# Edge ranks from signs on ScalarE and one comparison on VectorE, and 56 small weight loads issued during the hops, in a graph network kernel

## The chip, the cores and the metric

One NeuronCore of a Trainium2 chip runs the whole program. The metric is the device time of one execution in microseconds (us). The kernel before has a median of 2892.84 us over 3 runs (2889.46 to 2898.82).

## The reference, cut to what matters

3125 nodes with 64 features, 53125 edges (50000 drawn, and one loop per node), sorted by their destination node, with a weight and three attributes each. Four graph layers run one after another:

```python
edge_index = jnp.stack([src, dst])
x = _layernorm(x + _L0_gnn_ref(x, src, dst))                      # 10 hops over edge counts, degree-normalised
x = _layernorm(x + _L1_gnn_ref(x, edge_index, edge_weight, eps))  # (1+eps) x + weighted sum over edges
x = _layernorm(x + _L2_gnn_ref(x, edge_index, edge_attr_3, ...))  # 3 attention layers: sigmoid gate per edge,
                                                                  # uses W_e1, b_e1, Wa1, ba1 with the attributes
x = _layernorm(x + _L3_gnn_ref(x, edge_index, edge_weight, theta_forward, theta_backward))
```

Every layer is a sum over edges, `segment_sum(f(x[src]), dst)`. The kernel turns the edges into dense matrices of 128 x 128 blocks, one pair (destination block, source block) of nodes at a time, and multiplies by them.

## The kernel before, in words

Nodes stand in B = 25 blocks of 128 (the last has 53). Edges stand in 416 tiles of 128. The stages are ordered, with a barrier of all engines between them:

**Reading the edges** (`edges_in`). The edges land as rows, VectorE splits each node number into block and place, and forms `key = 25 * destination block + source block` (L160). Key rows and block rows go to DRAM, and TensorE turns the fields into columns.

**Counting** (`count_edges`). One-hot matrices and scans give how many edges of each bucket (pair of blocks) come ahead of every tile, and for each destination block b the number `chunks[b]` of half-chunks of 13 tiles that hold its edges. Counted from the inputs (sorted by destination, some 17 tiles per block), the last tile of blocks 19 to 24 is 340, 356, 373, 390, 408 and 415, so these blocks need 27, 28, 29, 31, 32 and 32 half-chunks: tile 390 is the first one of the 31st.

**Ranking and sending** (`send_and_build`, the loop over `NCH` = 16 chunks of 26 tiles). To give each edge its slot, the kernel needs its rank among the edges of its own tile with the same key. SyncE broadcasts a chunk's keys to all partitions (L2095, two buffers), and in the first four chunks the block rows as well (L2091, one buffer, reloaded when L2151 has read it). VectorE compares the keys of a tile with each of its edges (`same`, L2154), masks with "later in the tile" (L2157), and TensorE sums over the partitions with a column of ones (L2323, 26 matmuls). VectorE adds the bucket's base, forms a slot number for each edge (L2161 to L2177, `g.index`), and GpSimd sends each tile's records to their slots in DRAM with one indirect DMA (L2123, 416 in all), in the order of tiles. After a half-chunk and six tiles it waits for that half-chunk's landing and counts `chunk_landed` up.

**Building** (the same function, the loop over `units`). VectorE starts it after its last chunk of ranks. For each destination block, in order, SyncE waits until `chunk_landed` has reached `chunks[b]`, and until VectorE has weighed block b-2 (`weighed`), then loads the block's records (L2108, two buffers). VectorE prepares them (`prepare`, first instruction L2201) and makes one-hot matrices in 7 units (L2233, L2239), TensorE transposes them and multiplies them into counts and weights (L2344 to L2365), and ScalarE and VectorE copy results out; ScalarE's queue stores them. ScalarE waits for all 16 chunks of ranks (`indexed`) first. A further wait, for all half-chunks, stands ahead of ScalarE's copies of the last two blocks.

**Hops** (`hop_layer`). Ten products with the counts held on chip, TensorE and VectorE alone. In the last hop SyncE loads the first 9 of the 25 rows of weight matrices (L2414) into memory that comes free.

**Weighted layer** (`weighted_layer`, `row_sweeps` with `first`). VectorE first normalises the features in five groups (`norm`, which at q = 0 also clears the tile `raw`, L2782). TensorE takes the rows of weights in pairs (L2603). SyncE issues the 56 small loads of attention weights into `raw` (`raw_loads`, L2755 and L2758), then the remaining 16 rows (L2577), each when the slot that it goes to has been used; VectorE clears the diagonal of each row as it lands (L2647). After row 9, `more_vector` makes the attention tables out of `raw` (L2828 on).

**Attention** and the **last layer** follow. The last layer squares a tile of features per chunk into a small tile (L3502) and reduces it (L3595).

## Time and profile before

| | us |
|---|---|
| median of 3 runs | 2892.84 |
| the profiled execution, its own time | 2893.68 |
| its span | 2890.9 |
| TensorE busy | 2420.0 (84%) |
| VectorE busy | 2009.9 (70%) |
| ScalarE busy | 846.5 (29%) |
| GpSimd busy | 591.8 (20%) |
| mean granted clock of TensorE | 0.917 |

The busy shares are means over stages with different limits. A stage's limit is read from the table of stretches, and from the timeline where one instruction waits for another. Start times are counted from the start of the span. An engine's next instruction can start before the former has ended in the profile, so a start-to-start distance is often shorter than the duration shown.

### The profile page before, as it was taken

What the parts mean: (1) busy time and instruction counts of PE and PEld (TensorE: products, weight loads), DVE (VectorE), ACT (ScalarE), POOL (GpSimd) and SP (SyncE); (2) the same over time, 40 slices, a digit from 0 to 9 for tenths busy, and PEclk for the clock granted to TensorE, in tenths of its full rate; (3) what the DMA queues carried; (4) which work ended last, traced back from release to release, by engine and by line L of the source; (5) the groups of instructions that cost most, each with busy time, mean ns of one, the idle gap of its engine ahead of it and who ended that gap; (6) DMA issues with size and microseconds to landing.
All of it is one profiled execution on the core that took longest, in us unless ns stands there. A gap on an engine that the chain in (4) does not pass through costs nothing. (4 is left out here: it accounts for less than half of the span.)

```text
span 2890.9 us, 85185 instructions
## 1 busy us (share of the span) xinstructions
PE 2420.0 (84%) x31941; PEld 2169.1 (75%) x31942; DVE 2009.9 (70%) x5233; ACT 846.5 (29%) x2461; POOL 591.8 (20%) x1022
## 2 busy tenths in 40 slices
PE   1011888887999999977999999899998999977997
PEld 1011888886999999943899998899997999973443
DVE  6788999998434444352888888788887898973002
ACT  1000788786000000000433333333333333330001
POOL 0377777770000000000011112111111010010000
PEclk7555899999999999998899999999999999998998
DMA  1743666665000000265333334333332333319665
GB/s 52 216 166 111 204 224 222 222 225 188 2 2 2 2 2 2 106 248 253 128 116 134 112 128 176 109 134 110 130 133 82 135 134 134 133 55 404 291 254 202
DMA packets 119592, 410.66 MB, mean 142 GB/s; under 512 B 33180, under 2 KB 58584, under 8 KB 96984
## 3 DMA queue, kind: packets, MB, share of 16 engines
q1 hardware_dynamic: 49266, 314.32, 29.0%
q10 hardware_dynamic: 56806, 92.10, 8.9%
q0 software_dynamic: 13312, 1.30, 0.6%
q8 instruction: 151, 2.47, 0.4%
q14 instruction: 57, 0.47, 0.1%
HBM read 313.86 MB, written 93.79 MB: 141 GB/s over the span
## 5 line engine op out<-in xcount | busy, mean ns | idle before, releaser
L3004 PE MATMUL e_z_ps<-e_weighted_hot,e_edge 128*128 128x128 f32 x3900 | 553.7, 284 | 29.9 <-PE e_edge_ps L2990 14.9
L3207 DVE TENSOR_SCALAR e_weighted_hot<-iota_free,att_dst_loc,e_attention 128x128 f32<-128x128 f32 x1950 | 563.8, 351 | 0.8 <-ACT e_attention L3082 0.7
L2984 PE MATMUL e_edge_ps<-e_node_parts,e_hot_in 128*128 128x128 bf16 (+1 forms) x5850 | 539.2, 220 | 11.2 <-POOLq L3173 10.3
L3004 PEld LDWEIGHTS e_z_ps<-e_weighted_hot,e_edge 128*128 128x128 f32 x3900 | 479.3, 193 | 41.3 <-issue 22.9
L2987 PE MATMUL e_edge_ps<-e_node_parts,e_hot_in 128*128 (+1 forms) x5850 | 489.7, 193 | 0.0
L2123 POOL DMA_INDIRECT bucket_slots<-sent_rec,sent_index x416 | 408.7, 982 | 229.9 <-issue 124.3
L2984 PEld LDWEIGHTS e_edge_ps<-e_node_parts,e_hot_in 128*128 128x128 bf16 x5850 | 395.0, 99 | 21.6 <-POOLq L3173 11.7
L3079 ACT COPY e_edge<-e_edge_ps 128x256 f32<-128x256 f32 (+1 forms) x525 | 187.6, 357 | 716.8 <-DVE e_scored L3194 643.3
L2987 PEld LDWEIGHTS e_edge_ps<-e_node_parts,e_hot_in 128*128 128x128 bf16 x5850 | 356.5, 98 | 0.0
L3194 DVE SCALAR_TENSOR_TENSOR e_scored<-e_edge_ps,att_wa 128x256 f32<-128x256 f32 (+1 forms) x525 | 211.0, 402 | 79.4 <-PE e_edge_ps L2990 70.7
L2499 DVE TENSOR_REDUCE fast_hop_total<-chip_hop_ps 128x320 f32<-128x960 f32 x50 | 57.9, 1157 | 297.9 <-PE chip_hop_ps L2430 297.9
L3199 DVE TENSOR_REDUCE e_logit<-e_scored 128x4 f32<-128x256 f32 (+1 forms) x525 | 210.4, 401 | 46.8
L2430 PE MATMUL chip_hop_ps<-fast_parts_even,first_rows 128*128 128x192 bf16 x2250 | 195.0, 251 | 24.7 <-DVE fast_parts_even L2448 12.7
L2430 PEld LDWEIGHTS chip_hop_ps<-fast_parts_even,first_rows 128*128 128x128 bf16 x2250 | 191.6, 100 | 28.0 <-issue 15.2
L3080 ACT ACTIVATE e_edge<-e_edge_ps 128x256 f32<-128x256 f32 (+1 forms) x525 | 196.6, 374 | 0.0
L2990 PE MATMUL e_edge_ps<-att_w_attr,e_attr_in 128*128 128x128 bf16 x1950 | 195.7, 220 | 0.0
L2233 DVE TENSOR_TENSOR build_hots<-build_held_ps,build_recs 128x1024 bf16<-128x1024 f32 x150 | 182.5, 1216 | 14.7 <-PE build_weight_ps L2365 14.5
L2365 PE MATMUL build_weight_ps<-build_src_w,build_dst_f 128*128 128x128 f32 x1200 | 185.1, 301 | 4.3 <-ACT build_dst_f L2288 3.6
L2430 PE MATMUL chip_hop_ps<-fast_parts_odd,first_rows 128*128 128x192 bf16 x2250 | 186.4, 246 | 0.0
L2430 PEld LDWEIGHTS chip_hop_ps<-fast_parts_odd,first_rows 128*128 128x128 bf16 x2250 | 185.7, 98 | 0.0
L3147 POOL TENSOR_TENSOR e_newton<-e_inv 128x2 f32<-128x2 f32 (+1 forms) x117 | 23.0, 196 | 776.0 <-DVE e_inv L3240 760.8
L2724 ACT ACTIVATE setup_root<-setup_var 128x5 f32<-128x5 f32 x5 | 1.0, 208 | 564.0 <-DVE setup_var L2791 564.0
(347 smaller groups left out, 3621.6 us busy)
## 6 DMA issues: line engine op xcount, KB each, us to landing
e_hot_in<-hot_rows SPq DMA_DIRECT2D x75, 1664.0 KB, 6.5
last_rows<-weight_rows SPq DMA_DIRECT2D x32, 1600.0 KB, 16.1
first_rows<-weight_rows SPq DMA_DIRECT2D x25, 1600.0 KB, 20.2
hot_rows<-build_hot_out ACTq DMA_DIRECT2D x150, 256.0 KB
weight_rows<-build_w_out ACTq DMA_DIRECT2D x150, 256.0 KB
last_early_rows<-weight_rows SPq DMA_DIRECT2D x21, 1600.0 KB, 17.5
send_keys<-key_rows SPq DMA_DIRECT2D x16, 1664.0 KB, 6.8
e_attr_in<-attr_cols SPq DMA_DIRECT2D x75, 224.0 KB, 6.9
```

The costliest lines, as they stand in the source:

```text
L2123: nc.gpsimd.indirect_dma_start(out=g.bucket_slots[:, :], out_offset=bass.IndirectOffsetOnAxis(ap=g.index[:, c:c + 1], axis=0), in_=g.rec[: ...
L2365: mm = nc.tensor.matmul(weight_ps[:, u % 2, to * P:(to + 1) * P], dst_at(b, of)[:, t, :], src_at(b, of)[:, t, :], start=(k == 0), stop=(k ...
L2430: mm = nc.tensor.matmul(ps[:, place(m + (p + q) % 2 * 8)], counts.at(q * G + m, k * P, (k + 1) * P), parts[p][:, k, :, :].rearrange("p t d ...
L2984: nc.tensor.matmul(place[:, D:3 * D], hot_at(r, 0, j), of(j if j < B else b, k, slice(D, 3 * D)), start=(t % 2 == 0 and k == 0), stop=Fals ...
L2987: nc.tensor.matmul(place[:, D:2 * D], hot_at(r, 1, j), of(b, k, slice(0, D)), start=False, stop=False, skip_group_check=True)
L2990: mm = nc.tensor.matmul(edge_ps[:, s, t, 0:2 * D], attr_in[:, r, q * P:(q + 1) * P], w.attr[:, t, l, :], start=False, stop=(t % 2 == 1), s ...
L3004: mm = nc.tensor.matmul(z_ps[:, r, 0:P], edge[:, q, t, :], weighted[:, q, t, :], start=(q == 0 and t == 0), stop=(4 * q + t == J - 1))
L3079: nc.scalar.copy(edge[:, q, 0:k, 0:D], edge_ps[:, s, 0:k, 2 * D:3 * D])
L3080: nc.scalar.activation(edge[:, q, 0:k, D:2 * D], edge_ps[:, s, 0:k, 0:D], ACT.Relu).then_inc(edge_done, 1)
L3194: nc.vector.scalar_tensor_tensor(out=scored[:, s, 0:k, :], in0=edge_ps[:, s, 0:k, D:2 * D], scalar=0.0, in1=w.wa2[:, l, :].unsqueeze(1).br ...
L3199: nc.vector.tensor_reduce(logit[:, q, 0:k], scored[:, s, 0:k, :], AX.X, ALU.add).then_inc(scored_done, 1)
L3207: ins = nc.vector.tensor_scalar(weighted[:, q, t, :], g.iota_free[:, :], w.dst_loc[:, bass.ds(tile, 1)], att[:, q, t:t + 1], ALU.is_equal, ...
```

## The change

Two edits, and what they need. In the ranks, with `place = 128 * key + p` for the edge on partition p, a tile's rank is half the sum of the signs of (place of the edge asked for - place of each edge) plus 63.5, less the number of edges with a smaller key. The sign comes from 26 ScalarE activations per chunk with a bias column, the smaller keys from one VectorE comparison, and TensorE sums both with two matmuls per tile into one column. The key rows in DRAM now hold places. `same`, its mask and the column of ones are gone.

```diff
@@ edges_in
-            ).then_inc(split, 1)
+            ).then_inc(split if prefix else own, 1)
+            if not prefix:
+                dve.wait_ge(own, 9)
+                nc.vector.scalar_tensor_tensor(out=key_f[:, :, :], in0=key_f[:, :, :], scalar=float(P),
+                                               in1=g.iota_free[0:R, :].unsqueeze(1).broadcast_to([R, NG, P]),
+                                               op0=ALU.mult, op1=ALU.add).then_inc(split, 1)
@@ send_and_build, SyncE
-                since(sp, same_ready, q - 1)
+                since(sp, lower_ready, q - 1)
+                since(sp, order_ready, q - 1)
@@ VectorE
+            nc.vector.tensor_scalar(s.negative[:, :], key_col, -float(P), g.iota_part[:, 0:1], ALU.mult, ALU.subtract).then_inc(places_ready, 1)
+            nc.vector.tensor_scalar(next_key, key_col, float(P), float(P), ALU.mult, ALU.add).then_inc(places_ready, 1)
...
-                nc.vector.tensor_tensor(s.same[:, h, :, :], s.keys[:, h, :].rearrange("p (t e) -> p t e", e=P),
-                                        key_col[:, cols].unsqueeze(2).broadcast_to([P, C2, P]), ALU.is_equal).then_inc(same_ready, 1)
-                dve.wait_ge(same_ready, q + 1)
-                nc.vector.tensor_tensor(s.same[:, h, :, :], s.same[:, h, :, :], later.unsqueeze(1).broadcast_to([P, C2, P]),
-                                        ALU.mult).then_inc(ranked, 1)
+                dve.wait_ge(places_ready, 2)
+                nc.vector.tensor_tensor(s.lower[:, h, :, :], s.keys[:, h, :].rearrange("p (t e) -> p t e", e=P),
+                                        next_key[:, cols].unsqueeze(2).broadcast_to([P, C2, P]), ALU.is_ge).then_inc(lower_ready, 1)
...
-                nc.vector.tensor_tensor(s.place_i[:, 0, :]..., s.base[:, :]..., look_ps[h][:, :, CH * B:CH * B + CH], ALU.add)
+                nc.vector.scalar_tensor_tensor(out=s.place_i[:, 0, :]..., in0=look_ps[h][:, :, CH * B:CH * B + CH],
+                                               scalar=(P - 1) / 2.0, in1=s.base[:, :]..., op0=ALU.add, op1=ALU.add)
@@ ScalarE, ahead of its wait for all ranks
+            act.wait_ge(places_ready, 2)
+            for q in range(NCH):
+                act.wait_ge(keys_in[q % 2], q // 2 * 16 + 16)
+                since(act, looked, q - 1)
+                for j in range(C2):
+                    sign = nc.scalar.activation(s.order[:, q % 2, j, :], s.keys[:, q % 2, j * P:(j + 1) * P], ACT.Sign,
+                                                bias=s.negative[:, q * C2 + j:q * C2 + j + 1])
+                sign.then_inc(order_ready, 1)
@@ TensorE
-                pe.wait_ge(ranked, q + 1)
+                pe.wait_ge(lower_ready, q + 1)
+                pe.wait_ge(order_ready, q + 1)
                 for j in range(C2):
                     at = CH * B + j % CH
-                    mm = nc.tensor.matmul(look_ps[h][:, j // CH, at:at + 1], s.same[:, h, j, :], s.ones[:, :], start=True, stop=True)
+                    nc.tensor.matmul(look_ps[h][:, j // CH, at:at + 1], s.lower[:, h, j, :], s.count[:, 0:1], start=True, stop=False)
+                    mm = nc.tensor.matmul(look_ps[h][:, j // CH, at:at + 1], s.order[:, h, j, :], s.count[:, 1:2], start=False, stop=True)
@@ hop_layer: SyncE, first in the stage; VectorE, right behind its first sem_inc
+            g.raw.loads(sp)
+            nc.vector.memset(g.raw.raw[:, :, :], 0.0).then_inc(g.raw.zeroed, 1)
@@ row_sweeps, SyncE; norm, VectorE
-                if first and n == ring:
-                    first.raw_loads(sp)
-        if q == 0:
-            nc.vector.memset(self.raw[:, :, :], 0.0).then_inc(self.zeroed, 1)
@@ last layer, ScalarE (and VectorE's reduction reads the same place)
-                nc.scalar.activation(squares[:, n % 2, 0:count, :], z[:, blocks_of(c), :], ACT.Square).then_inc(squared, 1)
+                nc.scalar.activation(scaled[1][:, blocks_of(c), :], z[:, blocks_of(c), :], ACT.Square).then_inc(squared, 1)
```

`g.raw.loads` is the former `raw_loads`, word for word (a wait for the cleared tile, then 56 DMAs), now of a class of its own whose tile lives from the hops to the end; the tile `squares` that made room for it is gone.

## Rows read from the trace of the kernel before

**Rows 1.** Stretches: busy us of PE, PEld, DVE, ACT, POOL; clock; DMA share; GB/s

```profile
83.00:284.90 201.90, 26.70 (x832) 24.60 (x832) 170.07 (x190) 0.00 (x0) 134.87 (x135) 0.50 0.57 176
284.90:707.00 422.10, 361.74 (x4725) 339.59 (x4725) 394.91 (x708) 340.21 (x625) 273.85 (x282) 0.92 0.65 220
...
1254.50:1373.00 118.50, 83.98 (x409) 34.77 (x409) 48.91 (x124) 5.04 (x13) 0.00 (x0) 0.87 0.60 245
```

**Rows 2.** Scatters of L2123, all, then the 409th and the 416th (timeline: start, us)

```profile
L2123 POOL DMA_INDIRECT bucket_slots<-sent_rec,sent_index x416: 971/972/2745, 108.5 to 643.4; - x139
...
634.41 0.97 POOL L2123 DMA_INDIRECT bucket_slots<-sent_rec,sent_index  x1 [0.30 <-issue]
...
643.38 0.97 POOL L2123 DMA_INDIRECT bucket_slots<-sent_rec,sent_index  x1 [0.30 <-issue]
```

**Rows 3.** Timeline of VectorE: first instruction of blocks 0, 22 and 24

```profile
286.64 0.21 DVE L2201 COPY build_held_ps<-build_recs 128x26 f32<-128x26 f32 x1
...
653.21 0.20 DVE L2201 COPY build_held_ps<-build_recs 128x26 f32<-128x26 f32 x1
...
684.82 0.20 DVE L2201 COPY build_held_ps<-build_recs 128x26 f32<-128x26 f32 x1
```

**Rows 4.** DMA issues: KB of each, us to landing

```profile
att_w_table<-in_L_gnn_W_node_dram ACTq DMA_DIRECT2D x1, 48.0 KB, 2.3
...
send_keys<-key_rows SPq DMA_DIRECT2D x16, 1664.0 KB, 6.8
```

**Rows 5.** Timeline of chunk 0 of the ranks, then of the third pair of loads

```profile
97.20 3.62 DVE L2154 TENSOR_TENSOR send_same_key<-send_keys,build_weight_ps 128x3328 bf16<-128x3328 f32 x1 [1.92 <-DMA send_keys<-key_rows]
...
104.53 0.85 PE L2323 MATMUL build_turn_ps<-send_ones,send_same_key 128*128 128x1 bf16 x26 [8.33 <-DVE send_same_key L2157]
...
108.53 2.75 POOL L2123 DMA_INDIRECT bucket_slots<-sent_rec,sent_index  x1 [102.78 <-DVE sent_index L2177]
...
110.25 1.70 SPq L2091 DMA_DIRECT2D send_blks<-blk_rows  x4
...
124.51 3.62 DVE L2154 TENSOR_TENSOR send_same_key<-send_keys,build_weight_ps 128x3328 bf16<-128x3328 f32 x1 [1.05 <-DMA send_keys<-key_rows]
```

**Rows 6.** Timeline of chunk 4 of the ranks, and the start of chunk 5

```profile
150.75 3.62 DVE L2154 TENSOR_TENSOR send_same_key<-send_keys,build_weight_ps 128x3328 bf16<-128x3328 f32 x1
...
154.40 3.62 DVE L2157 TENSOR_TENSOR send_same_key<-send_same_key,build_weight_ps 128x3328 bf16<-128x3328 bf16 x1
...
161.96 3.62 DVE L2154 TENSOR_TENSOR send_same_key<-send_keys,build_weight_ps 128x3328 bf16<-128x3328 f32 x1
```

**Rows 7.** Groups of ScalarE by form: busy us, mean ns

```profile
L3082 ACT ACTIVATE e_attention<-e_logit,att_ba 128x4 f32<-128x4 f32 x450 | 134.0, 298 | 0.0
...
L3506 ACT ACTIVATE last_end_root<-last_end_var 128x4 f32<-128x4 f32 x5 | 0.9, 188 | 0.0
```

**Rows 8.** Timeline of ScalarE, two activations in a row

```profile
1505.27 0.28 ACT L3080 ACTIVATE e_edge<-e_edge_ps 128x128 f32<-128x128 f32 x1
1505.44 0.30 ACT L3082 ACTIVATE e_attention<-e_logit,att_ba 128x2 f32<-128x2 f32 x1
```

**Rows 9.** Timeline of the key rows' step in `edges_in`

```profile
26.71 0.69 DVE L160 SCALAR_TENSOR_TENSOR key_f<-dst_blk_f,src_blk_f 104x512 f32<-104x512 f32 x1
```

**Rows 10.** Stretch of the build in which the clock fell (columns of rows 1)

```profile
307.00:311.00 4.00, 3.48 (x30) 3.29 (x30) 3.51 (x5) 2.52 (x7) 2.92 (x3) 0.54 0.73 250
```

**Rows 11.** Timeline where the weighted layer starts

```profile
1255.24 0.38 DVE L2782 MEMSET setup_raw<- 128x384 f32 x1
1255.65 0.49 DVE L2785 TENSOR_TENSOR hop_hs<-hop_hs,fast_x 128x320 f32<-128x320 f32 x1
...
1262.72 7.43 PE L2603 MATMUL by_weight_acc<-first_rows,fast_x 128*64 128x128 f32 x28 [11.02 <-DVE first_rows L2647]
...
1274.53 44.69 SPq L2577 DMA_DIRECT2D first_rows<-weight_rows  x16
```

**Rows 12.** Stretch of row loads (columns of rows 1)

```profile
1281.00:1345.00 64.00, 50.47 (x242) 19.11 (x240) 14.89 (x48) 0.00 (x0) 0.00 (x0) 0.92 0.99 418
```

More of the change, by code:

```diff
@@ L1973, in __init__ @@
         self.hot_t = sb("hot_turned", [P, 4, C2 * P], BF16)
-        self.same = sb("same_key", [P, 2, C2, P], BF16)
-        self.ones = sb("ones", [P, 1], BF16)
+        self.lower = sb("lower_key", [P, 2, C2, P], BF16)
+        self.order = sb("order_of_edges", [P, 2, C2, P], BF16)
+        self.count = sb("rank_columns", [P, 2], BF16)
+        self.negative = sb("negative_place", [P, T])
         self.off = sb("no_edge", [P, T])
@@ L2031, in send_and_build @@
         look_ps = [turn_ps.bitcast(F32), count_ps]
-        key_col, later = weight_ps[:, 0, 0:T], weight_ps[:, 1, 0:P]
+        next_key, key_col = weight_ps[:, 0, 0:T], weight_ps[:, 1, 0:T]
         iota = held_ps[:, 0:P]
@@ L2040, in send_and_build @@
         hot_ready = sem("send_hot_ready")
-        same_ready = sem("same_key_ready")
-        ranked = sem("ranked")
+        lower_ready = sem("lower_keys_ready")
+        order_ready = sem("order_ready")
+        places_ready = sem("places_ready")
         looked = sem("looked")
@@ L2133, in _ @@
             nc.vector.memset(g.x[:, B - 1, :], 0.0).then_inc(x_zeroed, 1)
-            nc.vector.tensor_scalar(later, g.iota_free[:, :], g.iota_part[:, 0:1], None, ALU.is_gt).then_inc(own, 1)
-            nc.vector.memset(s.ones[:, :], 1.0)
+            nc.vector.memset(s.count[:, 0:1], -1.0)
+            nc.vector.memset(s.count[:, 1:2], 0.5).then_inc(own, 1)
             nc.vector.scalar_tensor_tensor(out=key_col, in0=g.dst_blk[:, :], scalar=float(B), in1=g.src_blk[:, :],
@@ L2166, in _ @@
                 dve.wait_ge(steps_done, q * NS + 3)
-                nc.vector.tensor_tensor(s.place_i[:, 0, :].rearrange("p (k t) -> p k t", k=2), s.base[:, :].rearrange("p (k t) -> p k t", k=2),
-                                        look_ps[h][:, :, CH * B:CH * B + CH], ALU.add).then_inc(taken, 1)
+                nc.vector.scalar_tensor_tensor(out=s.place_i[:, 0, :].rearrange("p (k t) -> p k t", k=2),
+                                               in0=look_ps[h][:, :, CH * B:CH * B + CH], scalar=(P - 1) / 2.0,
+                                               in1=s.base[:, :].rearrange("p (k t) -> p k t", k=2),
+                                               op0=ALU.add, op1=ALU.add).then_inc(taken, 1)
                 dve.wait_ge(taken, q + 1)
@@ L2679, in __init__, with loads @@
         self.dst_loc = sb("dst_loc", [P, S.fast_tiles])
+class RawWeights:
+    def __init__(self, nc, g, S, ctx, right):
+        self.g, self.S = g, S
+        self.raw = right("setup_raw", [P, S.layers, P])
+        self.zeroed = ctx.enter_context(semaphore(nc, "setup_zeroed"))
+        self.raw_in = ctx.enter_context(semaphore(nc, "setup_raw_in"))
+    def loads(self, sp):
+        g, raw, L = self.g, self.raw, self.S.layers
+        sp.wait_ge(self.zeroed, 1)
+        for j in range(4):
+            for cols, of, bias in ((slice(0, D), g.W_e1, g.b_e1), (slice(D, P), g.Wa1[:, 2 * D:2 * D + 3, :], g.ba1)):
+                sp.dma_start(raw[32 * j:32 * j + 3, :, cols], bias.unsqueeze(0).broadcast_to([3, L, D])).then_inc(self.raw_in, 16)
+                for c in range(6):
+                    at = 32 * j + 3 + 3 * c
+                    sp.dma_start(raw[at:at + 3, :, cols], of.rearrange("l e d -> e l d")).then_inc(self.raw_in, 16)
 class FirstSteps:
@@ L2691, in __init__ @@
         self.squares = sb("squares", [P, S.blocks, D])
-        self.raw = sb("raw", [P, L, P])
+        self.raw, self.raw_in = g.raw.raw, g.raw.raw_in
         self.split = sb("split", [P, 3, L, P], BF16)
@@ L2701, in __init__ @@
         self.recs = sb("recs", [P, S.fast_tiles, S.fast_rec])
-        self.zeroed = sem("zeroed")
-        self.raw_in = sem("raw_in")
         self.eps_in = sem("eps_in")
@@ L2748, in load_records @@
                       g.bucket_slots[:, :].rearrange("(p t) f -> p (t f)", p=P)).then_inc(self.recs_in, 16)
-    def raw_loads(self, sp):
-        g, raw, L = self.g, self.raw, self.S.layers
-        sp.wait_ge(self.zeroed, 1)
-        for j in range(4):
-            for cols, of, bias in ((slice(0, D), g.W_e1, g.b_e1), (slice(D, P), g.Wa1[:, 2 * D:2 * D + 3, :], g.ba1)):
-                sp.dma_start(raw[32 * j:32 * j + 3, :, cols], bias.unsqueeze(0).broadcast_to([3, L, D])).then_inc(self.raw_in, 16)
-                for c in range(6):
-                    at = 32 * j + 3 + 3 * c
-                    sp.dma_start(raw[at:at + 3, :, cols], of.rearrange("l e d -> e l d")).then_inc(self.raw_in, 16)
     def turn_weights(self, pe, bank):
@@ L3352, in last_layer_by_rows @@
         part = sb("part", [P, 2, 8, D])
-        squares = sb("squares", [P, 2, 4, D])
         w_inv2 = sb("w_inv_squared", [P, B])
@@ L3594, in _ @@
                 dve.wait_ge(squared, n + 1)
-                step(nc.vector.tensor_reduce(end_var[:, m], squares[:, n % 2, 0:size, :], AX.X, ALU.add))
+                step(nc.vector.tensor_reduce(end_var[:, m], scaled[1][:, m, :], AX.X, ALU.add))
                 nc.vector.tensor_scalar(end_var[:, m], end_var[:, m], 1.0 / D, S.eps, ALU.mult, ALU.add).then_inc(end_var_ready, 1)
@@ L3692, in by_bucket @@
                 g.w_inv = right("fast_w_inv", [P, B])
+                g.raw = RawWeights(nc, g, S, ctx, right)
                 hop_layer(nc, g, S)
```

1 line of the change is left out of this document (removed).

## The prediction

> **What bounds the kernel now.** I read the table of stretches first. The ranks (83 to 284.9 us) are VectorE's: 170 of 202 us busy, ScalarE idle. The build (284.9 to 707) is VectorE's too, 395 of 422 us. The weighted layer (1254.5 to 1373) has no engine near its span [rows 1]; from 1281 to 1345 its DMA share is 0.99 at 418 GB/s, so there the row loads bound it [rows 12].
>
> Then I asked what else runs through ranks and build. GpSimd's 416 scatters go from 108.5 to 643.4 us [rows 2]: (643.38 - 634.41) / 7 = 1.28 us each, one after another, across both stages. The build of block b must wait for its half-chunks, which come off that line at 13 x 1.28 = 16.6 us each. A second clock therefore runs beside VectorE's, and the slack between them is what a faster rank stage can win.
>
> **That slack.** VectorE starts block 0 at 286.64, block 22 at 653.21 and block 24 at 684.82 [rows 3]: (684.82 - 286.64) / 24 = 16.6 us a block, the last two at 15.8. Block 22 needs half-chunk 31, counted up after the 409th scatter, at 634.41 + 0.97 = 635.4 [rows 2]. Its records (78 KB) then take an issue of 0.3 and a landing, for which I take the 2.3 us of a 48 KB load [rows 4]: 638.0. So block 22 has 653.2 - 638.0 = 15.2 us of slack, the least of all: for block 21 the count is two half-chunks (33 us) earlier and the start one block earlier, and for blocks 23 and 24 the last scatter ends at 644.4, landed and loaded by some 650 against starts at about 669 and 685. However early the build begins, block 22 can't start before 638.0, as long as the scatters begin when they do now.
>
> **The ranks.** Each chunk loses the mask on VectorE, whose start-to-start price is 154.40 - 150.75 = 3.65 us [rows 6], and gains 26 more matmuls, 0.85 us by the row of 26 [rows 5]. A chunk from the fourth on takes 161.96 - 150.75 = 11.2 us [rows 6]; it would take 11.2 - 3.65 + 0.85 = 8.4, if the signs keep up.
>
> Signs: 26 per chunk of 128 x 128 with a bias column. A 128 x 128 activation takes 0.28 us, and the next one starts 0.17 after it [rows 8]. A bias column costs extra: 298 ns for 128 x 4 with one (att_ba), 188 without [rows 7], so 0.11 more. That gives 0.28 us start to start, 26 x 0.28 = 7.3 us, to 0.30 (a reading of memory where these rows read PSUM); bounds are 26 x 0.20 = 5.2 (the column free) and 26 x 0.40 = 10.4 (no overlap). I take 7.7, near the first. It is under 8.4, and ScalarE works a chunk ahead of VectorE on the second key buffer, so VectorE's chain sets the pace. The key buffer is given back by the later reader: two chunks need 7.7 + 6.8 (a load of keys [rows 4]) + 0.5 of issue = 15.0 us, against 16.8, so that holds too.
>
> The Trainium skill, "ScalarE: Activation LUTs", section "What ACT_TABLE_LOAD costs", speaks against the cheap reading: an ACTIVATE with a pointer bias takes about 280 ns + 0.833 ns per element, 387 ns here, and back-to-back ones overlap by 93 ns. By it the estimate is 26 x 0.294 = 7.6 us for a chunk, against 5.2 with the column free; the rows just named agree.
>
> In the first four chunks loads set the pace. Block rows and keys are asked for when L2151 has read the last ones, and the keys land 124.51 - 110.25 = 14.3 us later [rows 5]. The later work there waits for the signs, now behind the landing: 7.7 + 1.7 (52 matmuls) in place of 3.65 + 3.65 + 0.85. That is 1.3 us more per latency, some 2 us at chunk 4, which then starts at about 153. Twelve chunks of 8.4 end at 254, and the build begins near 256 in place of 286.6. By VectorE's clock alone that would be 31 us gained. But 256 + 22 x 16.6 = 621 for block 22 is well before 638, so the scatters decide. VectorE will wait at L2201 of blocks from about the 18th on, longest ahead of block 22.
>
> **The start of the scatters** is thus what counts, and it gets later. Chunk 0: the keys land at 97.2 and the matmuls start at 104.53 [rows 5]; now the signs end at 97.2 + 7.7 = 104.9 and the second 26 matmuls add 0.85: +1.3 us (bounds -1.2 and +4.0 by the two prices of a sign). Ahead of that, the product that makes places out of keys costs one more 0.69 [rows 9] before anything is stored or turned: +0.7. Four small operations in the setup of the ranks lie under the wait for block rows: nothing. So the scatters move by +2.0.
>
> Blocks 22 to 24 now follow a pause of TensorE. Its granted clock can be at 1.2 GHz then, as it was at 0.54 of full speed in 307 to 311, where it was busy 3.5 of 4 us [rows 10] and so late for VectorE. I allow +1.0 (bounds 0 and 3: a block of 16.6 against the 15.8 of the last two, once and, rounded up, three times). Build: 15.2 - 2.0 - 1.0 = 12.2 us gained.
>
> **The 56 loads.** In the weighted layer they hold SyncE up to 1274.53, when it first asks for row 9. The first pair of rows is used up when the 28 matmuls from 1262.72 end, at 1270.15 [rows 11]. Without the loads ahead, the request goes out 4.4 us sooner. From there to 1345 the DMA engines are full [rows 12], so each landing comes as much sooner; TensorE, 50 of 64 us busy, keeps up, and what is late next is still the last row. The clearing of `raw` leaves the head of VectorE's chain, 1255.65 - 1255.24 = 0.4 us [rows 11]. The records that `more_vector` waits for come from ScalarE's queue at the old time; if that wait now holds row 10, there are some 5 us of room before the last rows feel it. Together 4.8; I take 4.5 (bounds 1 and 5). In the hops, the issue (18.9 us here, from the clearing's end at 1255.6 to 1274.53, 0.34 a load) lies on an idle SyncE, whose next duty is 500 us later. The clearing goes ahead of the first scales there, under ScalarE's table load: 0 to 0.4, taken as 0.2. The squares of the last layer go to another place at the same size: nothing.
>
> **Sum.** 12.2 + 4.5 - 0.2 = 16.5 us off the profiled execution's 2893.7 (span 2890.9 and 2.8 around it): 2877.2. That execution lay 0.8 above the median of 2892.84, so against the median: 2876.4.
>
> **Rivals.**
> (a) The scatters don't hold the build, because their pace isn't fixed or the count comes sooner: all 31 us of the rank stage arrive. For it: no wait for records shows in the trace of before. Against: 1.28 us apiece throughout, with VectorE's load at 84% or 94%. Time: 2893 - 31 - 4.5 + 1 = 2858.
> (b) The moved loads win nothing, because `more_vector`'s wait for the records, or the first pair of rows alone in flight, gives the 4.4 us back. Against: the queue is full from 1281. Time: 2892.8 - 12.2 = 2881.
> (c) The low clock after the pause stays for the three last blocks and costs 3 us in each: 9 in place of 1. For it: the four slow microseconds of [rows 10] came in the middle of a busy build. Against: that stretch was short. Time: 2884.
> (d) Slower: signs don't overlap. At 0.40 us each a chunk takes 10.4; chunk 4 starts at about 162, the build at 162 + 12 x 10.4 + 3 = 290, and block 24 at 290 + 398 = 688, 3 us later than now; with the 4.5 of the loads that is no change. From 0.42 us on it is slower: at 0.50 us, 13 a chunk, chunk 4 at 170, the build at 329, +42: 2931. For it: no activation with a bias column stands twice in a row in the trace. Against: every other pair of activations overlaps [rows 8].
>
> **How the numbers follow.** Forecast 0.74, (a) 0.06, (b) 0.09, (c) 0.06, (d) 0.05. The forecast's own range, from the bounds (scatters -0.5 to +4.7, clock 0 to 3, loads 1 to 5), is 2871 to 2885; a few us of noise (the runs of before spread over 9) give 2868 to 2886, which takes (b) and (c) in and leaves (a) and (d) out. A measurement tells about 0.3% from no change, 8.7 us, here below 2884.2. Faster: 0.87; same: 0.09, from (c), part of (d) and the weak ends of both terms; slower: 0.04.
>
> **What would show it.** L2201's group gets waits for the records' DMA, about 16 us ahead of block 22, which starts at 640 +- 2. The first scatter starts at 110.5, the last near 645.4, at the same 1.28. The rank stage ends near 254, signs stand 0.28 to 0.30 apart. Row 9 is asked for 4.8 us sooner after the weighted layer's start than now, near 1257 on the span's clock (1274.5 - 12.2 - 4.8). I am wrong if the build ends some 30 us sooner than at 707, or less than 7 us sooner, or if the scatters' pace moves.

## The result and the profile after

The changed kernel takes 2870.19 us (median of 4 runs, 2866.22 to 2871.62) against 2891.79 for the kernel before in the same session: ratio 0.9919, 95% interval 0.9899 to 0.9939, 21.6 us off. The forecast was 2876.4 with a range of 2868 to 2886. The measured time lies in it, 6 us lower. As the traces and the experiments show, the miss is a sum of errors of both signs.

The page of the profiled execution after (busy us of each engine, then the busy share of two engines in 40 slices, in tenths):

```profile
PE 2425.3 (85%) x32357; PEld 2177.7 (76%) x32358; DVE 1953.9 (68%) x5220; ACT 969.4 (34%) x2877; POOL 594.0 (21%) x1022
...
DVE  5578999978444444343888887888886998972002
ACT  1397878865000000001443333333333333320001
```

ScalarE's 123 us more and VectorE's 56 us less are the signs and the mask; in the third slice of 71.6 us, the ranks, ScalarE is now 0.9 busy and VectorE 0.7. This execution took 2866.22 us, the lowest of its four, where that of before lay near its median; so the two traces differ by 27.5 us, 6 more than the medians. The table adds up the traces. Its stages are cut where one instruction of both kernels starts: the first of block 24, the first of the weighted layer, and the first `e_z_ps` matmul behind it.

| stretch | before | after | difference | foreseen |
|---|---|---|---|---|
| start to block 24 | 684.82 | 666.79 | -18.0 | -12.2 |
| block 24 to weighted layer | 569.9 | 561.2 | -8.7 | +0.2 |
| weighted layer | 120.0 | 118.0 | -2.0 | -4.5 |
| the rest | 1516.1 | 1517.2 | +1.1 | 0 |
| span | 2890.9 | 2863.2 | -27.7 | -16.5 |

**The head of the ranks.** Timeline of the kernel after, chunk 0 (start, us, instruction, then in brackets the idle time before it and who ended it), which answers to [rows 5] and [rows 2]:

```profile
97.94 7.70 ACT L2298 ACTIVATE send_order_of_edges<-send_keys,send_negative_place 128x128 bf16<-128x128 f32 x26 [35.70 <-DMA send_keys<-key_rows]
...
105.79 0.16 PE L2343 MATMUL build_turn_ps<-send_rank_columns,send_lower_key 128*128 128x1 bf16 x1 [8.98 <-ACT send_order_of_edges L2298]
...
110.47 2.75 POOL L2132 DMA_INDIRECT bucket_slots<-sent_rec,sent_index  x1 [104.71 <-DVE sent_index L2188]
...
254.07 0.21 DVE L2212 COPY build_held_ps<-build_recs 128x26 f32<-128x26 f32 x1
```

26 signs take 7.70 us, TensorE waits for them, the scatters start at 110.5 in place of 108.5, and block 0 starts at 254.1 in place of 286.6 [rows 3]. The stretches of the ranks and of the rest of the build (columns of [rows 1]) show who does the work now:

```profile
83.00:251.50 168.50, 37.70 (x1248) 35.73 (x1248) 112.67 (x174) 122.65 (x416) 108.13 (x107) 0.50 0.68 211
251.50:689.30 437.80, 361.68 (x4725) 339.44 (x4725) 396.07 (x709) 340.30 (x625) 301.09 (x310) 0.90 0.63 212
```

The rank stage is 168.5 us in place of 201.9. The build behind it has VectorE at the same work, 396 us, in a longer stretch, 437.8 in place of 422.1 us: most of the difference is VectorE's wait for records. The timeline of blocks 22 to 24, their loads and the scatters shows it:

```profile
629.08 0.97 POOL L2132 DMA_INDIRECT bucket_slots<-sent_rec,sent_index  x1 [0.30 <-issue]
...
631.25 0.32 SPq L2117 DMA_DIRECT2D build_recs<-bucket_slots  x1
...
633.24 0.20 DVE L2212 COPY build_held_ps<-build_recs 128x26 f32<-128x26 f32 x1 [14.12 <-DMA build_recs<-bucket_slots]
...
636.83 0.97 POOL L2132 DMA_INDIRECT bucket_slots<-sent_rec,sent_index  x1 [0.30 <-issue]
...
645.77 0.97 POOL L2132 DMA_INDIRECT bucket_slots<-sent_rec,sent_index  x1 [0.30 <-issue]
...
650.98 0.21 DVE L2212 COPY build_held_ps<-build_recs 128x26 f32<-128x26 f32 x1 [0.69 <-DMA build_recs<-bucket_slots]
...
666.79 0.20 DVE L2212 COPY build_held_ps<-build_recs 128x26 f32<-128x26 f32 x1
```

The scatter at 629.08 is the 403rd, the last of the half-chunk that block 22 needs, 636.83 the 409th and 645.77 the last. Block 22's load is asked for at 631.25, 1.2 us after the 403rd ended, not after the 409th. The load for block 23 goes out at 648.47, behind the last scatter, and VectorE waits for it once more, 0.69 us. Blocks 1 to 21 start without a wait.

**The weighted layer** (timeline of the kernel after), which answers to [rows 11]:

```profile
1227.96 0.19 DVE L2662 COPY by_weight_fold<-ident 64x64 f32<-64x64 f32 x1 [0.32 <-PEq L2395]
...
1243.46 24.06 SPq L2598 DMA_DIRECT2D first_rows<-weight_rows  x10
...
1247.42 0.47 ACTq L2785 DMA_DIRECT2D setup_recs<-bucket_slots  x1
...
1269.37 0.75 DVE L2842 COPY att_dst_loc<-setup_recs 128x650 f32<-128x650 f32 x1 [15.96 <-DMA setup_recs<-bucket_slots]
...
1280.40 3.26 PE L2624 MATMUL by_weight_acc<-first_rows,fast_x 128*64 128x128 f32 x10 [14.11 <-DVE first_rows L2668]
```

The same three places in the kernel before, whose stage starts at 1254.71:

```profile
1274.61 0.45 ACTq L2747 DMA_DIRECT2D setup_recs<-bucket_slots  x1
...
1289.08 0.76 DVE L2816 COPY att_dst_loc<-setup_recs 128x650 f32<-128x650 f32 x1
...
1299.88 1.55 PE L2603 MATMUL by_weight_acc<-first_rows,fast_x 128*64 128x128 f32 x6 [6.87 <-DVE first_rows L2647]
```

Row 9 is asked for 15.5 us after the stage's start in place of 19.8: 4.3 us sooner, where 4.8 were foreseen. The records are asked for on ScalarE's queue as late as before (19.5 us after the start, 19.9 before), but they land 22 us after that request and not 14. VectorE waits 16 us for them, with row 10's clearing queued behind. TensorE, idle for 14.1 us in place of 6.9, gets row 10 at 1280.4, 52.4 us after the start of the stage (45.2 before).

### The profile page after: what moved, and what is told of

Its sections match the earlier page's. It is cut to its first block and busy times, and to the rows that moved or that the text cites. A ratio compares the mean times of both kernels' runs of the same rounds, so it can differ in the third digit from the quotient of the medians.

```text
span 2863.2 us, 86480 instructions
## 1 busy us (share of the span) xinstructions
PE 2425.3 (85%) x32357; PEld 2177.7 (76%) x32358; DVE 1953.9 (68%) x5220; ACT 969.4 (34%) x2877; POOL 594.0 (21%) x1022
## 5 line engine op out<-in xcount | busy, mean ns | idle before, releaser
L3010 PE MATMUL e_edge_ps<-e_node_parts,e_hot_in 128*128 128x128 bf16 (+1 forms) x5850 | 541.8, 220 | 11.6 <-POOLq L3199 10.4
L3010 PEld LDWEIGHTS e_edge_ps<-e_node_parts,e_hot_in 128*128 128x128 bf16 x5850 | 396.1, 99 | 22.1 <-POOLq L3199 11.7
L2522 DVE TENSOR_REDUCE fast_hop_total<-chip_hop_ps 128x320 f32<-128x960 f32 x50 | 57.9, 1158 | 289.2 <-PE chip_hop_ps L2452 289.2
L2452 PE MATMUL chip_hop_ps<-fast_parts_even,first_rows 128*128 128x192 bf16 x2250 | 188.3, 247 | 22.7 <-DVE fast_parts_even L2470 13.2
```

The source lines that it names most:

```text
L2452: mm = nc.tensor.matmul(ps[:, place(m + (p + q) % 2 * 8)], counts.at(q * G + m, k * P, (k + 1) * P), parts[p][:, k, :, :].rearrange("p t d ...
L3010: nc.tensor.matmul(place[:, D:3 * D], hot_at(r, 0, j), of(j if j < B else b, k, slice(D, 3 * D)), start=(t % 2 == 0 and k == 0), stop=Fals ...
```

## The experiments

The kernel before, run beside them, had medians of 2892.62 (26 runs, with the first four experiments), 2891.56 (7, with the next four) and 2890.82 (19, with the last four). The body of the hop loop is two hops of five steps each, and it runs five times, so TensorE goes back to its start four times. A step takes 10.3 us from one of VectorE's reductions to the next (L2499 before, L2522 after), also from the first hop of the body to the second; only the four steps that hold a way back to the start, a "turn", take longer. "Turns" below is what these four take above 10.3 us each, in sum.

**Each edit alone.** The first kernel is the changed one with the 56 loads and the clearing put back into the weighted layer:

```diff
-            g.raw.loads(sp)                  # SyncE, in the hops
+                if first and n == ring:
+                    first.raw_loads(sp)      # SyncE, in the weighted layer
```

> Only the edit of the ranks; the 56 loads stay in the weighted layer. Theory (the scatters hold the build, and the length of TensorE's program decides how much the hop loop's four turns cost): block 24 starts 18 us sooner than before, at 667, the four turns cost 10 us beyond a normal step as in the changed kernel (before: 19), together some 26 us sooner at the end of the hops; the weighted layer keeps its 120 us. Execution 2867 to 2872. Rival (the hops got faster because of the moved loads or by chance): the turns cost 19 us again, execution near 2876.

2867.94 us (2867.34 to 2871.87, 5 runs), ratio 0.9920 [0.9903, 0.9938]. Block 24 starts at 667.1, turns 10.4, weighted layer 120.1 us as before.

The second is the kernel before with the loads alone moved:

> Only the 56 loads moved; ranks as before. Theory: the build ends as before, the hop turns cost 19 us as before since TensorE's program is the same up to there, and the weighted layer is 2 us shorter: 2890, no change that can be told. Rival (the loads in the hops make them faster): turns at 10 us, execution near 2881. Rival (the 4.8 us of the prediction arrive in full where the scatters don't matter): 2888.

2893.70 us (2881.65 to 2903.17, 12 runs), ratio 1.0006 [0.9990, 1.0021]. Block 24 at 684.6, turns 18.9, weighted layer 118.1 us. The ranks bring the whole gain, the shorter hops included; the loads take 1.9 us off their stage and nothing that the total shows.

Even these 1.9 us aren't always there. The weighted layer takes 120.0 to 120.4 us in the four traces without the moved loads (the kernel before, as it is, with 32 matmuls and with the scatters held back, both below, and the first kernel of this section). Of the eight with the moved loads and with ScalarE's queue as it was, five show 117.7 to 118.1, but three show 120.3 to 120.4 (the later count, the slowed ranks and the 32 matmuls in the changed kernel, all below). The records land 14.4 to 15.7 us after their request in the first four, 21.3 to 23.0 in the five and 23.9 to 24.0 in the three. The kernel with the later count:

```profile
1250.41 0.48 ACTq L2785 DMA_DIRECT2D setup_recs<-bucket_slots  x1
...
1274.45 0.75 DVE L2842 COPY att_dst_loc<-setup_recs 128x650 f32<-128x650 f32 x1 [18.35 <-DMA setup_recs<-bucket_slots]
```

That the row loads, now asked for ahead of the records, are what delays them is argued from the order of the requests and from this split of the traces.

**The turns of the hop loop.** No edit touches the hops, and they became 8.7 us shorter with the ranks' edit. What differs ahead of them on TensorE is the number of instructions. So 32 one-column matmuls on idle operands went to the head of the ranks in the kernel before, and 96 in the changed one:

```diff
         def _(pe):
+            for c in range(32):
+                nc.tensor.matmul(look_ps[0][0:B, 0, 0:1], g.src_hot[:, c, :], g.src_hot[:, c, 0:1], start=True, stop=True)
             for q in range(NCH):
```

> The kernel before, with 32 matmuls of one column more at the start of TensorE's part of the ranks, where it waits for block rows anyway. They compute nothing that is used. 64 more instruction records shift TensorE's program as the change's 832 do, modulo 256. Theory (the place of the hop loop in the program decides the price of its turns): turns at 10 us in place of 19, execution 2882 to 2885. Rival (the turns differ for another reason, such as the sheer length or the moved loads): turns at 19, execution as before, within 1 us.

2883.36 us (2878.62 to 2890.01, 11 runs), ratio 0.9971 [0.9960, 0.9982]: work that nobody needs made the kernel 9 us faster. Turns 9.4 us, where the kernel before has 18.8.

> The changed kernel with 96 matmuls of one column more at the same place, 192 records, which with the change's 832 make 1024, a shift of nothing modulo 256. Theory (place of the loop): turns at 19 us again, execution 2878 to 2880. Rival (another reason): turns at 10, execution 2870.

2882.26 us (2879.48 to 2883.86, 8 runs), ratio 0.9962 [0.9950, 0.9974], 12 us slower than the changed kernel. Turns 26.2 us, more than the 19 expected, and the time is 2 us above what was expected.

> The changed kernel with 32 one-column matmuls at the head of the ranks in TensorE's program, the number that took the turns of the hop loop from 19 to 9 us over their step in the kernel before. They run on an idle engine. If only where the loop lies in TensorE's program sets the price of its four turns, this point is one more of that curve: it may be anything from 9 to 26 us, most likely between the 10 of 0 added and the 26 of 96 added, and the hops' length changes by just that. If matmuls at that place help by what they do (clock, order), it is 9 or less.

One run, 2875.97 us; turns 13.0 us. That is no more than other kernels with the changed ranks show (9.4 to 13.1), so this point doesn't tell an offset of 144 from one of 80 in the table below. The time lies above all four of the changed kernel; its trace has 2 to 3 us more up to block 24, in the turns and in the weighted layer.

The traces say what happens at a turn. Kernel before, first three turns:

```profile
820.53 1.16 DVE L2499 TENSOR_REDUCE fast_hop_total<-chip_hop_ps 128x320 f32<-128x960 f32 x1 [5.49 <-PE chip_hop_ps L2430]
...
822.55 2.89 PE L2430 MATMUL chip_hop_ps<-fast_parts_even,first_rows 128*128 128x192 bf16 x18 [2.13 <-DVE fast_hop_total L2499]
825.83 9.38 PE L2430 MATMUL chip_hop_ps<-fast_parts_even,first_rows 128*128 128x192 bf16 x110 [0.39 <-issue]
...
929.92 1.65 PE L2430 MATMUL chip_hop_ps<-fast_parts_even,first_rows 128*128 128x192 bf16 x18 [2.15 <-DVE fast_hop_total L2499]
933.09 12.12 PE L2430 MATMUL chip_hop_ps<-fast_parts_even,first_rows 128*128 128x192 bf16 x145 [1.52 <-issue]
...
1037.11 2.43 PE L2430 MATMUL chip_hop_ps<-fast_parts_even,first_rows 128*128 128x192 bf16 x18 [2.22 <-issue]
1040.40 11.83 PE L2430 MATMUL chip_hop_ps<-fast_parts_even,first_rows 128*128 128x192 bf16 x117 [0.86 <-issue]
```

Kernel after:

```profile
802.48 1.16 DVE L2522 TENSOR_REDUCE fast_hop_total<-chip_hop_ps 128x320 f32<-128x960 f32 x1 [5.49 <-PE chip_hop_ps L2452]
...
804.77 10.72 PE L2452 MATMUL chip_hop_ps<-fast_parts_even,first_rows 128*128 128x192 bf16 x128 [2.40 <-issue]
```

The changed kernel with 96 idle matmuls:

```profile
805.58 0.98 PE L2454 MATMUL chip_hop_ps<-fast_parts_even,first_rows 128*128 128x192 bf16 x10 [2.23 <-DVE fast_hop_total L2524]
...
808.38 12.41 PE L2454 MATMUL chip_hop_ps<-fast_parts_even,first_rows 128*128 128x192 bf16 x118 [1.81 <-issue]
```

```profile
q8 instruction: 150, 2.46, 0.4%
```

Nothing else uses the DMA engines there, so stretches with a DMA share show its packets. Kernel before, first turn (columns of [rows 1]):

```profile
819.90:821.00 1.10, 0.53 (x7) 0.30 (x4) 0.47 (x1) 0.00 (x0) 0.00 (x0) 1.00 0.06 15
821.00:823.00 2.00, 0.45 (x4) 0.46 (x5) 1.90 (x4) 0.00 (x0) 0.00 (x0) 0.94 0.00 0
823.00:824.50 1.50, 1.50 (x12) 1.43 (x10) 1.40 (x4) 0.00 (x0) 0.00 (x0) 0.50 0.06 11
824.50:827.00 2.50, 2.11 (x19) 1.85 (x18) 0.82 (x2) 0.00 (x0) 0.00 (x0) 0.67 0.00 0
```

One packet ends at 820.92, 1.6 us before TensorE goes on at 822.55; the next ends at 824.44, 1.4 us before it goes on at 825.83. The packets' times in the traces of all 14 kernels repeat this: TensorE goes on 1.6 to 1.9 us after the end of a packet at all 56 turns, and 1.2 to 1.5 us after one at the end of all 13 second halts.

The Trainium skill, "Runtime: NRT & Kernel Launch", section "Instruction fetch mechanics", states that instructions are refilled in 16 KiB blocks of 256, and that a taken branch whose target is outside the two-page window forces a fetch before the engine can go on. The trace agrees: its packets have 16 KB, and one stands ahead of each restart. The place of the second halt agrees too. Of the instructions that the engine's program shows, the changed ranks add 16 x 26 weight loads and as many matmuls, and one wait for each of 16 chunks: 848. With 96 idle matmuls and their weight loads it is 1040, which is four blocks of 256 and 16 instructions. So the loop should begin at the same place of a block as before, but 16 instructions, or 8 matmuls with their weight loads, later; and the halt comes after 10 in place of 18. By the same count the offsets and the turns are:

| kernel | instructions added, less whole blocks | turns, us |
|---|---|---|
| before; loads alone; scatters held back (below) | 0 | 18.8; 18.9; 16.4 |
| changed, 96 matmuls | 16 | 26.2 |
| before, 32 matmuls | 64 | 9.4 |
| changed (as it is, ranks alone, and the six kernels below without added matmuls, whose TensorE program is the same or a few waits longer) | 80 | 9.4 to 13.1 |
| changed, 32 matmuls | 144 | 13.0 |

Second halts occur only in the kernels of the first two rows. That what stands ahead of the loop sets the price of its turns is shown by the added matmuls, which cut it in one kernel and raised it in the other. That the halts are waits for instruction packets is read from the times above; the profile names no releaser for them.

The clock adds a part that differs from turn to turn. Stretches of the kernel before in its first and third turn, and of the kernel with the later count in its first:

```profile
822.50:825.80 3.30, 2.89 (x18) 2.59 (x19) 2.69 (x6) 0.00 (x0) 0.00 (x0) 0.54 0.03 5
...
1040.30:1044.00 3.70, 3.60 (x23) 3.42 (x23) 0.00 (x0) 0.00 (x0) 0.00 (x0) 0.50 0.02 4
...
804.80:808.00 3.20, 3.18 (x26) 3.10 (x27) 2.65 (x6) 0.00 (x0) 0.00 (x0) 0.66 0.02 5
```

In the first turn of the kernel before, 18 matmuls took 2.89 us at 0.54 of full speed, near the lower of the two levels; in its second, at full clock, 1.65 us. That cost nothing, since the halt behind them was 0.39 us in place of 1.52: the two turns take 14.5 and 14.3 us. In the third turn the clock was at 0.50 behind the second halt, and the turn took 16.5 us. In the eight kernels at offset 80 a turn takes 12.5 to 13.2 us at full clock (in the kernel after, all four do), and 14.2 to 14.5 where the clock fell, which it did once or twice in four of these traces. So the place costs some 1.5 us a turn at full clock, 6 us in all, and most of what is left of the 8.7 us between the two traces is the clock. In the mean of the traces, the turns are 18.1 us at offset 0 (three) and 11.1 us at offset 80 (eight): 7 us. Behind which turn the clock falls, no run here explains.

**When is a half-chunk counted?** The changed kernel waits for a landing nine tiles into the next half-chunk and not five:

```diff
-                    if c % CH == 5 and c >= CH:
+                    if c % CH == 9 and c >= CH:
```

> The changed kernel with each half-chunk counted after nine tiles more of scatters in GpSimd's program instead of five. Theory (GpSimd's queue takes its waits and counts some four scatters ahead of the scatter that the profile shows running, so the count comes 5.5 us sooner than read from the scatters): the records of block 22 are asked for 4 x 1.28 = 5.1 us later, at 636.4 instead of 631.3, still ahead of the start of the 413th scatter (641.9); block 22 starts at 638.4, block 23 at 655 instead of 651, the build ends 4 to 5 us later, execution 2874 to 2875. Rival (the count is held by the landing of the half-chunk, not by the place in the program): asked at 631.3 as now, 2870.

2870.75 us (2868.35 to 2872.24, 4 runs), ratio 0.9922 [0.9906, 0.9939]: the expected 4 to 5 us didn't come, and the rival stated there is what happened. The timeline of this kernel, the 403rd scatter and the load of block 22:

```profile
628.88 0.97 POOL L2132 DMA_INDIRECT bucket_slots<-sent_rec,sent_index  x1 [0.31 <-issue]
...
631.05 0.32 SPq L2117 DMA_DIRECT2D build_recs<-bucket_slots  x1
```

With the count placed four scatters (5.1 us) further on, the load still goes out 1.2 us after the half-chunk's last scatter. The count stands behind the 413th scatter in this kernel's program, and yet it comes while the rows show the 404th, nine scatters or some 11 us earlier. So GpSimd's program must be ahead of the scatters that the rows show, and wait at the count already when the half-chunk lands. The landing is what decides; in the changed kernel it let the load go 5.6 us before the 409th scatter starts (636.83 less 631.25).

**Are the scatters the bound, and how much room is there?** Eight clearings of an unused buffer hold the first scatter back, in the kernel before and in the changed one:

```diff
                 pool.wait_ge(indexed, q + 1)
+                for k in range(8 if q == 0 else 0):
+                    nc.gpsimd.memset(g.w_out[:, :, :], 0.0).then_inc(held_back, 1)
+                    pool.wait_ge(held_back, k + 1)
```

> The kernel before, with eight clearings of an unused buffer on GpSimd, one after the other, ahead of its first scatter: some 10 to 11 us by an estimate from 8 x 1.3 us (1536 numbers at about the pace of the 1536 a row takes elsewhere). Theory (the scatters' landing sets when blocks 22 and 23 may start, and in the kernel before it has 20 us to spare): the last scatter moves by the delay, blocks 22 to 24 start where they did (653, 669, 685), and the time stays within 2 us of before. Rival (scatters share something with the build, so that a later end costs in any case): blocks 22 to 24 move by some of it and the time grows by 3 us or more.

2892.55 us (2885.99 to 2897.82, 10 runs), ratio 1.0005 [0.9994, 1.0016]. The last scatter starts 11.1 us later, at 654.5, and no wait for records appears; the profiled execution, the fastest of the ten, even starts block 24 at 680.5.

> The changed kernel with the same eight clearings ahead of its first scatter. Theory (the scatters are the bound there): block 22 starts as much later as the scatters do, about 10 us after 633, block 24 at about 677, and the time grows by 10 us, to 2880. Rival (VectorE or the issue sets the build's end and the waits at block 22 only fill idle time): 0 to 5 us.

2882.03 us (2874.3 to 2885.62, 10 runs), ratio 0.9962 [0.9950, 0.9975], 11.8 us slower than the changed kernel. The last scatter starts 10.9 us later, and the timeline has blocks 22 and 24 11.1 and 11.3 us later:

```profile
644.33 0.20 DVE L2216 COPY build_held_ps<-build_recs 128x26 f32<-128x26 f32 x1 [13.38 <-DMA build_recs<-bucket_slots]
...
678.06 0.20 DVE L2216 COPY build_held_ps<-build_recs 128x26 f32<-128x26 f32 x1
```

A delay of 11 us costs nothing before and 11 us after: the bound has moved from VectorE to the scatters.

The other side of the same reading, VectorE slowed in the ranks:

```diff
+                if q >= 4:
+                    nc.vector.memset(g.w_out[:, :, 0:384], 0.0)
                 dve.wait_ge(keys_in[h], q // 2 * 16 + 16)
```

> The changed kernel with one more clearing on VectorE in each chunk of the ranks from the fifth on (1152 numbers, about 1 us each, some 12 us in all). Theory (blocks 22 and 23 wait for the scatters, and VectorE has 14 us to spare there): the rank stage ends and block 0 starts some 12 us later, at 266, the wait ahead of block 22 shrinks from 14 to about 2 us, block 24 starts at 667 as before, and the time stays at 2868 to 2871. Rival (the rank stage's VectorE time still counts in part): block 24 and the time are later by 3 us or more.

2868.82 us (2867.76 to 2873.74, 4 runs), ratio 0.9924 [0.9902, 0.9946]. Block 0 starts at 267.0, 13 us later, and block 24 at 667.1, as without it (666.8). The wait ahead of block 22 has shrunk:

```profile
634.91 0.21 DVE L2214 COPY build_held_ps<-build_recs 128x26 f32<-128x26 f32 x1 [4.47 <-DMA build_recs<-bucket_slots]
```

It is 4.5 us and not the 2 expected, since the load went out at 632.91, 2.5 us after the half-chunk's last scatter had ended (1.2 in the changed kernel). So 13 of the 33 us won in the rank stage aren't needed.

**The scatters' start.** In chunk 0, the first half-chunk's matmuls, slots and scatters go ahead of the second half's signs:

```diff
+                    if q == 0 and j == CH - 1:
+                        sign.then_inc(half_ordered, 1)
...
-                pe.wait_ge(order_ready, q + 1)
+                pe.wait_ge(*((order_ready, q + 1) if q else (half_ordered, 1)))
```

(and VectorE's slot steps of chunk 0 in two halves).

> The changed kernel with chunk 0 of the ranks handed to the scatters in two halves of 13 tiles: TensorE sums the first half when ScalarE has its 13 signs' tiles, VectorE forms its slot numbers, GpSimd starts. Theory (the last scatter decides when block 23 can start, VectorE has 14 us of slack ahead of block 22): scatters start some 4 us sooner (106.3 instead of 110.5) and end so, block 24 starts 4 us sooner at 663, the rest equal but for the hop turns. Rival (the build is held by VectorE or by something else than the scatters): block 24 at 666.8 or, with the added 1.5 us of small instructions, later.

2861.52 us (2858.76 to 2864.11, 4 runs), ratio 0.9896 [0.9880, 0.9913]: 8.7 us below the changed kernel. The first scatter starts at 105.2, 5.3 us earlier, and the last at 639.6, 6.2 us earlier; block 24 starts at 660.8, 6.0 us earlier (4 were expected).

**The records' load.** On ScalarE's queue in the weighted layer the load of the records goes ahead of the small loads and roots:

```diff
-                first.roots_and_loads(act)
                 first.load_records(act)
+                first.roots_and_loads(act)
```

> The changed kernel with ScalarE's load of the records (1950 KB, awaited by more_vector) as the first request of the weighted layer instead of the last of its queue. Theory (of the 4.8 us that the earlier row requests should give, 2.8 went back because the records land 22 us after their request, so that VectorE holds back row 10 until 1279.8 and TensorE idles 14 us): the 16 us wait of L2842 is gone, row 10 is cleared when it lands, rows end the layer again; 117.9 us become 106 to 111, execution 2859 to 2864. Rival (the rows' DMA alone bounds the layer, the wait was idle): 117.9 within 1 us, execution 2870.

2861.14 us (2858.86 to 2863.09, 4 runs), ratio 0.9892 [0.9876, 0.9909]: 9.1 us below the changed kernel. Timeline:

```profile
1226.89 0.34 ACTq L2785 DMA_DIRECT2D setup_recs<-bucket_slots  x1
...
1254.00 0.74 DVE L2842 COPY att_dst_loc<-setup_recs 128x650 f32<-128x650 f32 x1
...
1292.65 5.59 PE L2624 MATMUL by_weight_acc<-first_rows,fast_x 128*64 128x128 f32 x28 [1.37 <-DVE first_rows L2668]
```

The records land under the waits of the setup, VectorE clears each row as it comes, and the weighted layer takes 112.3 us (1226.92 to 1339.21) in place of 118.0, 1.3 us more than the longest expected. TensorE now waits for rows again. In the changed kernel it no longer did once it had row 10: the stretch of that kernel near the layer's end

```profile
1310.00:1320.00 10.00, 10.00 (x52) 3.77 (x49) 0.58 (x2) 0.00 (x0) 0.00 (x0) 1.00 0.33 138
```

has TensorE busy throughout, as it is to 1325.7, while the last row has landed by 1315.3.

**Both.**

> Both: half of chunk 0 first, and the records' load first in the weighted layer. Theory: the gains add, 4 us in the build and 7 to 12 in the weighted layer against the changed kernel, execution 2854 to 2860 if the hop turns stay at 10 us, since the parts lie in different stages. Rival: one of the two is given back, 2860 or above.

2855.94 us (2852.07 to 2857.53, 4 runs), ratio 0.9872 [0.9854, 0.9890], against 0.9919 for the change. It is 14.3 us below the changed kernel, where the two alone give 8.7 and 9.1; its turns were 11.7 us, against 10.1 and 9.4 in those two.

## Why the prediction was right, and where it was not

**Right: the signs.** 7.7 us for 26 were taken, 7.70 measured; a chunk from the fifth on takes 8.2 us in the mean (8.4 foreseen), chunk 4 starts at 153.2 (153), and block 0 at 254.1 (256). Rival (d), signs that don't overlap, is out. By the Trainium skill, "ScalarE: Activation LUTs", section "What ACT_TABLE_LOAD costs", the estimate was 7.6; the trace agrees with its 7.70.

**Right: what bounds the end.** The scatters kept their 1.28 us and their shift was +2.0 at the first (+2.0 foreseen) and +2.4 at the last (645.8, against 645.4). The wait stands ahead of block 22, and holding the scatters back moves the end one for one. Waits were foreseen from about the 18th block on; none came ahead of block 22. Rival (a), that all 31 us arrive, is out.

**Wrong: the slack of block 22.** The step "counted up after the 409th scatter, at 635.4" took the place of the count in the program for its time. The half-chunk's landing decides, so in the kernel before the load could have gone out 5.6 us before 634.4, at 628.8, 6.6 us sooner than assumed, and with the 2.0 us from issue to start (631.25 to 633.24) the slack was 653.2 - 630.8 = 22.4 us. The scatters' shift of 2.4 leaves 20.0. In the changed kernel block 22 therefore starts at 633.2 and not at 640 +- 2, 20.0 us sooner than before. Part of that is lost again: block 22 to 23 takes 17.7 us, with 0.69 of wait for the last half-chunk. That last landing, which the prediction had at some 650 and set aside as looser, is the bound that is left. The build gained 18.0 us in place of 12.2. With the prediction's own numbers for block 23, 669 less 650 and less the 2.0 of the scatters' shift, it would have been 17: the error lies in block 22's landing, which made the wrong block the tightest.

**Nearly right: the clock.** TensorE had no work from 621 us to about 636. After this pause the granted clock was low for longer than [rows 10] showed (stretches of the kernel after, columns of [rows 1]):

```profile
633.00:637.00 4.00, 1.22 (x11) 0.99 (x12) 3.59 (x14) 0.99 (x2) 3.09 (x4) 0.50 0.03 2
637.00:641.00 4.00, 4.00 (x36) 3.75 (x35) 3.77 (x5) 3.03 (x8) 3.09 (x4) 0.50 0.87 303
```

Block 22 took 17.7 - 0.7 = 17.0 us against 15.8, 1.2 more (1.0 allowed). It cost nothing, since VectorE had to wait 0.69 us for block 23's records even so. Block 23 took 15.8 us again, so rival (c) is out.

**Wrong: the loads.** The step that failed is "the records that `more_vector` waits for come from ScalarE's queue at the old time", with some 5 us of room. They were asked for at the old time, but landed 22 us after the request in place of 14. So row 10 reached TensorE 7.2 us later in the stage than before, though its request went out sooner. From there TensorE had work without a break, and it was TensorE and not the last row that ended the stage. 2.0 us of 4.5 showed up in the stage, none in three other traces with the same loads, and the total with this edit alone shows none of it (0.9990 to 1.0021). For this edit rival (b) was the truth; its total, 2881, missed only because the other terms were larger.

**Missing: the hops.** The prediction held them at their length, +0.2. They gave 8.7 us between the two traces (some 7 in the mean of all): the longer program ahead of the loop put it at a better place, where TensorE has no second halt at a turn, and the clock fell less often. Of these only the place belongs to the change. Nothing in the reasoning looked there, though [rows 1] end at the build and begin again at the weighted layer. That was luck: without it the change would have been at 2877 to 2879, 1 to 2.5 above the forecast. The parts, by the traces: 5.8 us more from the build, 8.9 more from the hops, 2.5 less from the loads, 1.1 less from the rest; some 6 us of their sum are the changed kernel's profiled execution lying lower among its runs than that of the kernel before. (By the prediction's own bounds its range begins at 2872 and not at 2871; with the noise added, nothing hangs on it.)

## What to carry to other kernels

When an engine that bounds a stage is made faster, look for the second chain that runs across the stage in parallel; its first and last item bound the gain, and starting it earlier (half a chunk first) then paid one for one. Where a wait of the queue stands some instructions behind an indirect DMA, reckon with the landing and not with the place of the wait in the program. When loads are asked for sooner, look at what else is in flight: here another load, asked for at the same time as before, landed 7 us later. Where a kernel has a loop on TensorE, a change anywhere ahead of it can move the time by several us without touching it: compare the loop's turns in both traces before the gain is given to the edit, or try a few idle instructions ahead of it.

## What the runs showed of the hardware that was not expected

- The same hop loop costs 9 to 26 us over its four turns beyond its steps, by what stands ahead of it in TensorE's program; 32 idle matmuls ahead of it made the kernel before 9 us faster. TensorE goes on 1.6 to 1.9 us after the end of a 16 KB instruction packet at each turn, and 1.2 to 1.5 us after one at each second halt.
- Behind a turn of that loop TensorE's granted clock can be low: 0.54 over 18 matmuls in 2.89 us in the kernel before, 0.50 behind its third turn. After TensorE's pause in the build of the kernel after it was 0.50 in the stretches 633 to 637 and 637 to 641.
- GpSimd's program was nine indirect DMAs (some 11 us) ahead of the rows that the profile shows of them: a wait moved by four of them changed nothing (ratios 0.9919 and 0.9922).
- ScalarE's load of the records (1950 KB) landed 14.4 to 15.7 us after its request where row 9 was asked for at the same time, and 21.3 to 24.0 where it was asked for 4 us earlier.
